# An attention, a GRU and a Runge-Kutta scan on one core: transfers of 16 partitions, two jobs moved to GpSimd, one score matmul issued twice

### What is the reference?

```python
def _L0_cond_ref(x, mask, Wq, Wk, Wv, b):
    Q, K, V = (proj(Wq), proj(Wk), proj(Wv))          # (B, 16, T, 8)
    att = jnp.einsum('bhqd,bhkd->bhqk', Q, K) * (1.0 / math.sqrt(Dh)) + b[0]
    m = mask[:, None, None, :]
    att = jax.nn.softmax(att * m + (1.0 - m) * NEG_INF, axis=-1)
    y = jnp.einsum('bhqk,bhkd->bhqd', att, V)
    return y.transpose(0, 2, 1, 3).reshape(B, T, C).transpose(0, 2, 1)
...
x = x + _L0_cond_ref(x, cond_2048, ...)
x = x + _L1_cond_ref(cond_2048, x, ...)               # GRU
x = x + _L2_cond_ref(cond_2048, cond_2048, x, ...)    # Runge-Kutta scan
x = x + _L3_cond_ref(x, cond_2048, ...)               # attention, one head
```

### What was edited?

`qs` and `ks` get another order of rows: product r of dimension d stands at row 8 d + r of the head's 64, so one transfer fills one product of both heads of a pair, 16 partitions with a step of 8. For that the columns of the transposed weights are permuted when they are copied out of PSUM (three copies for one). Rows 6 and 7 of each eight are filled by four new transfers of 512 KB from a tile `fill` of zeros (for `qs`) and ones (for `ks`), SP waits for these, and three of the rows of `qs` are then overwritten by ones. Mask and maxima stand at three of the rows 8 d + 7 each. Both score matmuls now contract all 64 rows. The split of the maxima (five operations instead of four) and the addition of y to `xs` move from DVE to GpSimd; `ynorm` gets a second buffer; the turn of the maxima comes one unit later. In `scores` the first of the two matmuls is issued twice, with the same operands and the same output.

```diff
-MASK_ROW = DH * len(Q_PART)
-MAX_ROW = MASK_ROW + PARTS
-ROWS = MAX_ROW + PARTS
+ROWS = 64
+MASK_ROW = DH - 1
+MAX_ROW = DH * (DH - PARTS) + DH - 1
-MAX_TURN = 2
+MAX_TURN = 3
...
# SP
-            sp.wait_ge(onesb_ready, 1)
-            src = onesb[:].unsqueeze(1).to_broadcast([PARTS, HP, B * D])
+            sp.wait_ge(fill_ready, 2)
+            for k, tile in enumerate((qs, ks)):
+                for e in range(2):
+                    at = 6 + e
+                    sp.dma_start(tile[at:P:8, :, :, :].rearrange("p h b t -> p (h b t)").rearrange("p (c n) -> p c n", c=2 * HP),
+                                 fill[at:P:8, k, :].unsqueeze(1).to_broadcast([16, 2 * HP, B * D // 2])).then_inc(rows_filled, 16)
+            sp.wait_ge(rows_filled, 4 * 16)
             for s in range(2):
-                for tile, at in ((qs, 64 * s + MASK_ROW), (ks, 64 * s + MAX_ROW)):
-                    sp.dma_start(tile[at:at + PARTS, :, :, :].rearrange("p h b t -> p h (b t)"), src).then_inc(ones_stacked, 16)
+                at = 64 * s + MASK_ROW
+                sp.dma_start(qs[at:at + 2 * DH + 1:DH, :, :, :].rearrange("p h b t -> p (h b t)").rearrange("p (c n) -> p c n", c=2 * HP),
+                             fill[at:at + 2 * DH + 1:DH, 1, :].unsqueeze(1).to_broadcast([PARTS, 2 * HP, B * D // 2])).then_inc(ones_stacked, 16)
...
             for hp in range(HP):
-                for s in range(2):
-                    for r in range(len(Q_PART)):
-                        for which, tile, part in ((0, qs, Q_PART[r]), (1, ks, K_PART[r])):
-                            at, of = 64 * s + DH * r, DH * (2 * hp + s)
-                            sp.dma_start(tile[at:at + DH, hp, :, :].rearrange("p b t -> p (b t)"),
-                                         qk_parts[which][of:of + DH, part, :]).then_inc(qk_stacked[hp], 16)
+                for r in range(len(Q_PART)):
+                    for which, tile, part in ((0, qs, Q_PART[r]), (1, ks, K_PART[r])):
+                        sp.dma_start(tile[r:P:DH, hp, :, :].rearrange("p b t -> p (b t)"),
+                                     qk_parts[which][hp:P:DH, part, :]).then_inc(qk_stacked[hp], 16)
...
# POOL
+            def split_max(h):
+                pool.wait_ge(mx_ready, B * (h + 1))
+                if h >= 2:
+                    pool.wait_ge(max_turned, h - 1)
+                nm = nmx[:, h % 2, :, :]
+                nc.gpsimd.tensor_scalar(nmx_whole[:], mx[:, h % 2, :], -1.0, None, ALU.mult).then_inc(nmx_step, 1)
...
+                nc.gpsimd.tensor_copy(nm[:, 0, :], nmx_whole[:]).then_inc(nmx_step, 1)
...
+                nc.gpsimd.tensor_tensor(nmx_rest[:], nmx_whole[:], nm[:, 0, :], ALU.subtract).then_inc(nmx_step, 1)
...
+                nc.gpsimd.tensor_copy(nm[:, 1, :], nmx_rest[:]).then_inc(nmx_step, 1)
...
+                nc.gpsimd.tensor_tensor(nm[:, 2, :], nmx_rest[:], nm[:, 1, :], ALU.subtract).then_inc(nmx_ready, 1)
+            def add_y(r):
+                h, at = r // PER_HEAD, GROUP * (r % PER_HEAD)
+                pool.wait_ge(ynorm_ready, r + 1)
+                x_g = xs[:, DH * h:DH * h + DH, :, at:at + GROUP].rearrange("p d o g -> p o g d")
+                nc.gpsimd.tensor_tensor(x_g, x_g, ynorm[:, r % 2, :, :, :], ALU.add).then_inc(x1_ready, 1)
+            pool.wait_ge(xs_ready, B // 2)
+            split_max(0)
+            split_max(1)
+            for h in range(H):
+                if h + 2 < H:
+                    split_max(h + 2)
+                for r in range(PER_HEAD * h, PER_HEAD * h + PER_HEAD):
+                    add_y(r)
...
# DVE: fill, the permuted copies; the split and the addition leave row_max and finish
+            for k in range(2):
+                nc.vector.memset(fill[:, k, :], float(k)).then_inc(fill_ready, 1)
...
+            for k in range(2):
+                nc.vector.tensor_copy(w0t[:, k, :].rearrange("p (s d i) -> p s d i", s=2, d=DH),
+                                      bank[7][:, P * k:P * k + P].rearrange("p (i s d) -> p s d i", s=2, d=DH)).then_inc(w0t_ready, 1)
...
                 if step == 1:
                     dve.wait_ge(recip_ready, r + 1)
+                    if r >= 2:
+                        dve.wait_ge(x1_ready, r - 1)
...
# PE, in scores
-                for t in range(2):
-                    mm = nc.tensor.matmul(s_bank[m % 3][:, D * t:D * t + D], qs[at:at + MAX_ROW, hp, b, P * t:P * t + P],
-                                          ks[at:at + MAX_ROW, hp, b, :], start=True, stop=True)
+                for t in (0, 0, 1):
+                    mm = nc.tensor.matmul(s_bank[m % 3][:, D * t:D * t + D], qs[at:at + ROWS, hp, b, P * t:P * t + P],
+                                          ks[at:at + ROWS, hp, b, :], start=True, stop=True)
                 mm.then_inc(s_ready, 1)
```

More of the change, by code:

```diff
@@ L86, in build @@
         vs = sb("vs", [P, B * 2, H, VCOL])
-        onesb = sb("onesb", [PARTS, B * D], BF16)
+        fill = sb("fill", [P, 2, B * D // 2], BF16)
         condb = sb("condb", [B, D])
@@ L99, in build @@
         recip = sb("recip", [P, HALF, GROUP, 1])
-        ynorm = sb("ynorm", [P, HALF, GROUP, DH])
+        ynorm = sb("ynorm", [P, 2, HALF, GROUP, DH])
+        nmx_whole = sb("nmx_whole", [P, 2 * B])
         xs = sb("xs", [P, T, HALF, B])
@@ L190, in build @@
         rec_loaded, wih_loaded, w3_loaded = sem("rec_loaded"), sem("wih_loaded"), sem("w3_loaded")
-        ident_ready, identb_ready, onesb_ready, ones_stacked, vs_filled = (
-            sem("ident_ready"), sem("identb_ready"), sem("onesb_ready"), sem("ones_stacked"), sem("vs_filled"))
+        ident_ready, identb_ready, fill_ready, rows_filled, ones_stacked, vs_filled = (
+            sem("ident_ready"), sem("identb_ready"), sem("fill_ready"), sem("rows_filled"), sem("ones_stacked"), sem("vs_filled"))
         w0t_tr, w0t_ready, xm_ready = sem("w0t_tr"), sem("w0t_ready"), sem("xm_ready")
@@ L292, in _ @@
                 src = mask_dram.rearrange("j b t -> j (b t)").unsqueeze(1).to_broadcast([PARTS, HP, B * D])
-                sp.dma_start(ks[at:at + PARTS, :, :, :].rearrange("p h b t -> p h (b t)"), src).then_inc(mask_stacked, 16)
+                sp.dma_start(ks[at:at + 2 * DH + 1:DH, :, :, :].rearrange("p h b t -> p h (b t)"), src).then_inc(mask_stacked, 16)
             sp.wait_ge(part3_ready, 8)
@@ L400, in _ @@
                 nc.gpsimd.tensor_copy(w3v[:, k, :], w3[:, 2, :]).then_inc(w3_ready, 1)
+            def split_max(h):
[4 more added lines that the diff above has]
+                nc.gpsimd.tensor_scalar(nmx_whole[:], mx[:, h % 2, :], -1.0, None, ALU.mult).then_inc(nmx_step, 1)
+                pool.wait_ge(nmx_step, 4 * h + 1)
+                nc.gpsimd.tensor_copy(nm[:, 0, :], nmx_whole[:]).then_inc(nmx_step, 1)
+                pool.wait_ge(nmx_step, 4 * h + 2)
+                nc.gpsimd.tensor_tensor(nmx_rest[:], nmx_whole[:], nm[:, 0, :], ALU.subtract).then_inc(nmx_step, 1)
+                pool.wait_ge(nmx_step, 4 * h + 3)
+                nc.gpsimd.tensor_copy(nm[:, 1, :], nmx_rest[:]).then_inc(nmx_step, 1)
+                pool.wait_ge(nmx_step, 4 * h + 4)
+                nc.gpsimd.tensor_tensor(nm[:, 2, :], nmx_rest[:], nm[:, 1, :], ALU.subtract).then_inc(nmx_ready, 1)
[12 more added lines that the diff above has]
+                    add_y(r)
             pool.wait_ge(prep_ready, 1)
@@ L509, in max_stack @@
                 at = 64 * (h % 2) + MAX_ROW
-                act.dma_start(qs[at:at + PARTS, h // 2, :, :].rearrange("p b t -> p (b t)"), nmx_dram[h]).then_inc(nmx_stacked[h % 2], 16)
+                act.dma_start(qs[at:at + 2 * DH + 1:DH, h // 2, :, :].rearrange("p b t -> p (b t)"), nmx_dram[h]).then_inc(nmx_stacked[h % 2], 16)
             def exponentials(n):
@@ L737, in _ @@
             dve.wait_ge(w0t_tr, 1)
[L738 removed]
+            for k in range(2):
+                nc.vector.tensor_copy(w0t[:, k, :].rearrange("p (s d i) -> p s d i", s=2, d=DH),
+                                      bank[7][:, P * k:P * k + P].rearrange("p (i s d) -> p s d i", s=2, d=DH)).then_inc(w0t_ready, 1)
+            nc.vector.tensor_copy(w0t[:, 2, :], bank[7][:, 2 * P:3 * P]).then_inc(w0t_ready, 1)
             dve.wait_ge(x_loaded, 16)
@@ L828, in finish @@
                     dve.wait_ge(recip_ready, r + 1)
[L829 to L833, removed]
+                    if r >= 2:
+                        dve.wait_ge(x1_ready, r - 1)
+                    nc.vector.tensor_tensor(ynorm[:, r % 2, :, :, :], y_turn[:, :, :, 0:DH], recip[:].to_broadcast([P, HALF, GROUP, DH]), ALU.mult).then_inc(ynorm_ready, 1)
             for m in range(LEAD):
@@ L840, in _ @@
                 r, step = divmod(n - (GROUP - 1) - NORM, GROUP)
-                if 0 <= r < NGROUP and step < 3:
+                if 0 <= r < NGROUP and step < 2:
                     finish(r, step)
@@ L939, in _ @@
             mm.then_inc(w0t_tr, 1)
-            pe.wait_ge(w0t_ready, 1)
+            pe.wait_ge(w0t_ready, 3)
             pe.wait_ge(x_loaded, 16)
```

(4 more changed lines are left out.)

16 lines of the change are left out of this document (1 added, 15 removed).

### What does the profiler show before the change?

The page is one execution under the profiler, slowest core; times in us unless marked ns, Lnnn a source line. Parts: engine busy times, 40 slices in busy tenths (PEclk is TensorE's granted clock), DMA queues, the critical chain, the costliest instruction groups (busy, mean ns, idle before and its releaser), DMA issues.

```text
span 1061.5 us, 48688 instructions
## 1 busy us (share of the span) xinstructions
PE 837.9 (79%) x18376; PEld 642.6 (61%) x18376; DVE 821.4 (77%) x5778; ACT 433.9 (41%) x2049; POOL 424.9 (40%) x2094
## 2 busy tenths in 40 slices
PE   4579999999967777777777777777777777777797
PEld 2334444443357777777777777777777777777575
DVE  5655555553059999999999999999999999999566
ACT  3234334444244444444444444444444444444331
POOL 3100000000045556555555555655555555556200
PEclk9555555555765555555555555555555555555699
DMA  4333331000000000000000000000000000000000
GB/s 145 51 51 52 52 50 33 3 3 2 1 2 4 4 4 4 4 4 4 4 5 4 4 4 4 4 4 4 4 4 4 4 5 4 4 4 4 2 11 31
DMA packets 8873, 15.68 MB, mean 15 GB/s; under 512 B 3392, under 2 KB 6270, under 8 KB 8510
## 3 DMA queue, kind: packets, MB, share of 16 engines
q1 hardware_dynamic: 7374, 11.13, 5.6%
q10 hardware_dynamic: 1264, 1.44, 0.4%
HBM read 4.62 MB, written 1.26 MB: 6 GB/s over the span
## 4 chain that ended last, share of the span: by engine, by line
DVE 57%; PE 25%; ACT 8%; issue 5%; SPq 3%; DMA 1%; POOL 0%; POOLq 0%; DVEq 0%; ACTq 0%
DVE tst L611 7%; DVE tst L615 6%; PE psum L1010 6%; PE psum L1024 6%; DVE cub L620 5%; ACT tst L447 5%; DVE base L628 5%; PE psum L995 5%; DVE u L606 4%; DVE p L631 4%; DVE gsum L600 3%; SPq L303 3%; ACT rz L429 3%; DVE q L634 2%; PE psum L1080 2%
## 5 line engine op out<-in xcount | busy, mean ns | idle before, releaser
L920 PE MATMUL psum<-tst,cpl_parts 128*128 128x8 bf16 x12288 | 411.9, 169 | 156.2 <-ACT tst L447 155.8
L920 PEld LDWEIGHTS psum<-tst,cpl_parts 128*128 128x128 bf16 x12288 | 370.6, 104 | 189.6 <-ACT tst L447 188.4
L904 PE MATMUL psum<-hst,whh_parts 128*128 128x24 bf16 (+2 forms) x4608 | 158.7, 174 | 7.5 <-DVE hst L596 2.7
L806 DVE TENSOR_REDUCE mx<-psum 128x2 f32<-128x512 f32 x128 | 87.2, 690 | 93.6 <-PE psum L995 93.2
L904 PEld LDWEIGHTS psum<-hst,whh_parts 128*128 128x128 bf16 x4608 | 143.1, 104 | 15.5 <-ACT psum L425 3.2
L447 ACT ACTIVATE tst<-q 128x16 f32<-128x16 f32 x256 | 55.3, 216 | 177.5 <-DVE q L634 177.5
L611 DVE TENSOR_TENSOR tst<-tst 128x16 f32<-128x16 f32 x512 | 93.6, 183 | 29.1 <-ACT tst L447 19.9
L407 POOL MEMSET qs<- 64x512 f32 x1 | 0.5, 519 | 267.2 <-ACT ks L545 267.2
L615 DVE TENSOR_TENSOR tst<-tst 128x16 f32<-128x16 f32 x512 | 99.7, 195 | 0.1
L995 PE MATMUL psum<-ks,qs 51*128 51x256 bf16 x256 | 79.6, 416 | 13.3 <-DMA ks<-k_parts 12.5
L628 DVE SCALAR_TENSOR_TENSOR base<-cub,lin 128x16 f32<-128x16 f32 x512 | 85.7, 167 | 0.2
(11 more groups left out here) (172 smaller groups left out, 1576.8 us busy)
## 6 DMA issues: line engine op xcount, KB each, us to landing
qs<-q_parts SPq DMA_DIRECT2D x96, 32.0 KB
ks<-k_parts SPq DMA_DIRECT2D x96, 32.0 KB
mask<-in_cond ACTq DMA_DIRECT2D x1, 1024.0 KB, 5.2
xn<-in_x SPq DMA_DIRECT2D x1, 1024.0 KB, 7.3
result<-qs SPq DMA_DIRECT2D x8, 128.0 KB, 1.7
whh<-in_L_cond_W_hh SPq DMA_DIRECT2D x1, 768.0 KB
q_parts<-in_L_cond_W_ih SPq DMA_DIRECT2D x1, 768.0 KB, 4.4
cpl<-in_L_cond_coupling SPq DMA_DIRECT2D x1, 256.0 KB
```

The source lines that it names most:

```text
L806: nc.vector.tensor_reduce(mx[:, h % 2, 2 * b:2 * b + 2], s_bank[m % 3].rearrange("p (t k) -> p t k", t=2), AX.X, ALU.max).then_inc(mx_read ...
L904: mm = nc.tensor.matmul(gh_ps[:, j, 0:g, :], whh_parts[:, w, k, P * j:P * j + P], h_up[:, 0:g, k, :], start=(w == 0 and k == 0), stop=(w = ...
L920: mm = nc.tensor.matmul(couple_ps[:, o, :], cpl_parts[:, w, k, P * o:P * o + P], t_up[:, g, k, :], start=(g == 0 and w == 0 and k == 0), s ...
```

### How long did it take before?

| what | before |
|---|---|
| median of 3 runs | 1062.46 us (1061.97 to 1065.26) |
| the profiled execution | 1063.42 us, span 1061.5 us |
| mean granted TensorE clock | 0.551 |
| PE / PEld busy | 837.9 us (79%) / 642.6 us (61%) |
| DVE busy | 821.4 us (77%) |
| ACT busy | 433.9 us (41%) |
| POOL busy | 424.9 us (40%) |

### What did the forecast say?

The prediction took TensorE at half clock (1.2 GHz) to bound the attention. Savings of 76.3 (loop), 7.0 (last groups), 2.9 (gi) and 2.0 us (start), 88.2 in all, took 1063.4 to a forecast of 975 us, range 958 to 1073.

### What happened to the run time?

Run time went down by 4.4%.

The changed kernel takes 1017.45 us against 1062.22 before, a ratio of 0.956 (95% interval 0.952 to 0.960). Three of its four runs took 1013.13 to 1017.94 us at a mean granted clock of 0.591 to 0.596; the fourth took 1064.92 us at 0.552, about the mean of the kernel before (0.551), so its clock hardly rose in the attention, and the ratio leaves it out. The profiled execution took 1016.95 us, 46.5 less than the profiled one before.

A forecast was written before the change was run, and what follows sets the result against it.

The forecast's parts named there:

- the rival of the late rise: Attention loop: clock rises when half the groups are done, 38 us less gain and 4 more cost, about 1017 us; chance 0.10.
- tail: Last four groups of the attention, without scores ahead: 3.3 us each instead of 5.06, bound by ACT, 7.0 us saved.
- the start: Ahead of the first stacked scores: earlier data against SP's new chain of fills, 2.0 us gained, between a loss of 2 and 6.2.
- When the clock rises, and that it stays: Attention loop: first two groups at the low clock, then 2.4 GHz held; 76.3 us saved over the loop.
- What lifts it: TensorE in the attention: repeated matmul, 64 rows and the stall's end together lift the clock, a bit likelier than not.
- The fast pace: Four units of the attention loop at 2.4 GHz: 3.8 us, floor 3.57, ceiling 4.17 with one exponential waited out per group.
- The slow pace: Four units of the attention loop at the low clock with the repeated matmul: 7.1 us each for the first two groups.
- The stall: PE's wait in the turn of the maxima behind DVE's ynorm: 1.01 us in about 13 heads goes, 13.1 us at low clock.
- GpSimd: Maxima split in the attention: five operations, 1.5 us per head, hidden because maxima are complete 3.8 us before their turn.
- Stacking: SP's transfers for a pair of heads: 8.05 us if issue is the pace, 16.1 if bytes are; 8.05 taken.
- gi: Matmuls behind the attention, 23.77 us with 5.7 at half clock: 2.9 us saved if the clock is up on entry.
- The rival of a low clock: Attention: clock stays at 0.50 and the repeated matmul is plain cost, 1071 us (1066 to 1079); chance 0.36.

The follow-up runs named there:

- the 983.44 us kernel: Changed kernel plus identity matmuls in TensorE's pauses ahead of the loop and the maxima turned one unit earlier (18 units of lead), repeat kept: 983.44 us, ratio 0.926.
- the kernel without the stall: Kernel before the change with only the maxima turned at step 3 of a head instead of step 2: 1054.14 us, ratio 0.990.
- the fill-ins alone: Changed kernel with TensorE multiplying x by the identity in the pauses ahead of the loop, repeat kept: 987.54, 998.42, 1042.94 and 1058.95 us.

### Why was the prediction right or wrong?

The direction was right and the range held the time, but the range, 958 to 1073 us, spans the forecast, two of the three rivals and a part of the third, so that says little. The forecast, 975 us, missed by 42: its case was a clock that rises after two groups and stays. What happened was nearest to the rival of the late rise, put at 0.10 and 1017 us. That its time was met almost exactly is luck: its loop and tail were to bring 83.3 - 42 = 41.3 us and brought 36.8, as the clock also fell, and the start brought 6.85 instead of 2.0. The prediction's own sign of being wrong, a clock of 0.50 in 80 to 200 us, came for 48 of these 120 us.

- **When the clock rises, and that it stays** is the step that failed. The prediction let one rise anywhere be enough, "if the clock then holds", from a single stretch of 3 us. The rise came after some nine groups, and it ended at 191.6 us. The argument against the late rise, that what lifts it once should lift it early, is refuted by the runs: in the changed kernel the clock rose at 120 us in one run and hardly in another (mean 0.552), and with another repeat or none at 192 or at 68 us. What fixes the moment stays open. Loop and tail were to bring 76.3 + 7.0 = 83.3 us and brought 36.8. Where the clock was held (the 983.44 us kernel) the tail came out near the prediction: 3.52 us a group instead of 3.3.
- **What lifts it.** The prediction named rows, repeat and the stall together. The runs part them in some measure: 64 rows brought six rises in one loop, but are neither needed (one rise at 51 and 54 with the repeat) nor enough (52.00 us of busy PE at 0.50); the stall came right ahead of all seven falls in the loops of the kernels that have it; the wait for the store came ahead of four falls; the repeat costs 21 us where the clock stays low, and that it helps to hold the clock is not shown.
- **The fast pace**, 3.8 us, was a term too low, and the ceiling, 4.17, too: 4.22. The group without a turn of the maxima takes 130.34 - 126.40 = 3.94; its floor, without the 0.1 for that turn, is 3.47. Of the 0.47 above, some 0.28 is the turn of y waiting for ACT's copy of it, some 0.11 the score matmuls, which take 0.11 instead of 0.105 each, and 0.07 the weighted sum (127.42 to 128.41). The other group adds the turn and the wait for ynorm, 0.46 us. The prediction saw ynorm as the next to be late, but left it inside a ceiling made of one exponential.
- **The slow pace**, 7.1 us, was right: 7.11.
- **The stall** is gone at the low clock, as said: no such wait from 66 to 118 us. Its end alone was worth 10.7 us instead of 13.1. At the high clock 0.46 us a head are back.
- **GpSimd**: hidden, as said. Its five operations run from 131.27 to 132.66 us in one head, 1.4 us, and the turn comes at 134.04.
- **Stacking**: mostly 0.63 us from issue to issue, so the issue is the pace, as taken. The Trainium skill says (DMA: Bandwidth & Descriptors, Why a DMA increments its semaphore by 16 and not by 1) that a transfer runs on the largest number of engines up to 16 that divides its slowest dimension. The trace agrees in so far as the bytes of a transfer doubled and the pace did not slow.
- **The start** was to bring 2.0 and at most 6.2 us; it brought 6.85. The fills took 14.5 us (9.08 to 23.61), just as estimated. The error was to add them to the old chain: they stand in place of four transfers of ones, which had held SP from 8.98 to 18.25 us, and behind them the mask's way takes 3.9 us (25.27 to 29.22) instead of 8.3 (18.29 to 26.62). So stacking began at 30.77, not at 40. The 16 units ahead took 55.47 - 44.29 = 11.2 us instead of 12.0.
- **gi** gained 1.5 instead of 2.9 us: the clock was down again on entry.
- **The rival of a low clock**, 1071 us less the 4.85 that the start gave beyond its term, comes to 1066; the run at the low clock took 1064.92, though no trace shows that its start was as early. The rival's upper bound, 1079, does not follow from the bounds of the start, which give 1075.

The Trainium skill says that sustained matmul activity releases the half clock (TensorE: Matmul & The Clock Gate, Part 1). The prediction doubted it for being busy as such, and the traces bear the doubt out: PE was busy 148.17 of 150.00 us in the kernel without the stall and 52.00 of 52.00 in the changed one, both at 0.50. The fall at 191.6 us came behind a pause of 1.37 us for a transfer that ACT waited for. The Trainium skill (same page, HAM oscillation — how this bites in real kernels) describes a kernel whose bursts of matmuls, between waits for transfers, start at the low clock again each time. The traces agree in four such waits of five; in one, of 2.54 us, the clock held, and that kernel's clock later fell without one.

### What carries over to other kernels?

Where TensorE is at half clock and nearly always busy, ask what it does and what interrupts it: raise the rows per matmul and take out the pauses together, for here neither alone gave more than 1%, and both together, with the earlier start, gave 4%. A clock that rises at no settled moment is a spread of 50 us between runs; lift it ahead of the loop, and move the transfers that an engine waits for away from its work, which together made the gain larger (7%, 983 us) and the runs agree. Work issued only to hold the clock costs its full time where the clock is low (21 us here); whether it pays once the clock is up has to be measured: here the medians favoured it in one pair of kernels of three.

### What was not expected?

- One fetch of instructions, 16,384 bytes in 1.35 us, on a DMA engine that carried a store of the maxima, was enough for a wait of 2.60 us on ACT, and the clock fell behind it; all five such waits stand behind such a fetch.
- With the repeat over 128 rows the clock rose later (192.0 us) than with that over 64 (119.9), in one profile each.
- Rises and falls vary from run to run of the same kernel: with the fill-ins alone 987.54 to 1058.95 us.
